# Mamba layer: delta from one Softplus pass of ScalarE in place of nine passes on three engines

## The edit

Before, ScalarE made |x|, relu(x), relu(|x| - 4.85), exp(-|x|), a square and a logarithm for each channel block; VectorE made a product from them and picked it by a mask where |x| is large; GpSimd added relu(x). Now one ScalarE pass with the function Softplus reads the bank and writes `delta`. It is done in two visits, at slots 23 and 25, of two channel blocks each; each visit loads the table of Softplus ahead of its passes and the table of Exp and Tanh behind them. The matmuls of blocks 2 and 3 move from slots 26 and 28 to slot 24. What waited for `picked` waits for `delta_ready`, which ScalarE now signals. The loads of the last group's gate weights get buffers of their own.

```diff
@@ -297,10 +296,7 @@
         bc = sb("bc", [2 * NS, GT])
         bT = sb("bT", [P, QT, NS])
         hv = hand.part["hv"].rearrange("p (r t) -> p r t", r=2)
-        ab = hand.part["abs_log"].rearrange("p (r t) -> p r t", r=2)
-        sq = sb("square", [P, GT])
-        small = sb("small", [P, GT], BF16)
-        square_bias, small_bias = sb("square_bias", [P, 1]), sb("small_bias", [P, 1])
+        late_wg, late_wh = sb("late_wg", [P, GT]), sb("late_wh", [P, GT // 2])
         ud = sb("skip", [P, 2, GT])
         delta = sb("delta", [P, DELTA_RING, GT])
         du = sb("du", [P, 2, GT])
@@ -352,7 +348,7 @@
         PE_Z, ACT_Z, DVE_Z = (2, 14, 16, 18), (3, 15, 17, 19), (3, 15, 17, 19)
         PE_DT, ACT_DT, PE_BC, ACT_BC = (12, 14), 16, (16, 18), 20
         PE_TURN_B, ACT_TURN_B = 20, 20
-        PE_DELTA, ACT_DELTA, ACT_LOG, DVE_DELTA, POOL_DELTA = (20, 22, 26, 28), (21, 23, 26, 29), (22, 25, 27, 30), (23, 25, 27, 31), (23, 25, 27, 31)
+        PE_DELTA, ACT_DELTA = (20, 22, 24, 24), (23, 25)
         POOL_DU, PE_DU, ACT_DU = {0: 25, 1: 27}, {0: 28, 1: 30}, {0: 28, 1: 30}
         POOL_DU_OWN, PE_DU_OWN, ACT_DU_OWN = {2: 0, 3: 3}, {2: 4, 3: 8}, {2: 5, 3: 9}
         POOL_BIAS = 4
@@ -528,7 +523,7 @@
 
                     pe.wait_ge(gated, k + 1)
                     if c == 0:
-                        pe.wait_ge(picked, 4 * (i + 1) + 4)
+                        pe.wait_ge(delta_ready, 4 * (i + 1) + 4)
                     if c == 1:
                         if i:
                             pe.wait_ge(sc_added, i)
@@ -553,7 +548,7 @@
 
                         pe.wait_ge(back_copied, 4 * (g - 2) + 3)
                     elif e == 1 and g:
-                        pe.wait_ge(picked, 4 * g)
+                        pe.wait_ge(delta_ready, 4 * g)
                     if e >= 2 and g:
 
                         pe.wait_ge(duT_copied, 4 * (g - 1) + e + 1)
@@ -604,8 +599,9 @@
                             last = nc.tensor.matmul(bank_r[0:2 * NS, :], w_x[:, c, RANK:], u[:, (4 * g + c) % U_RING, :], start=(c == 0), stop=(c == CI - 1))
                         if k:
                             last.then_inc(bc_ready, 1)
-                    if m in PE_DELTA:
-                        c = PE_DELTA.index(m)
+                    for c in range(CI):
+                        if m != PE_DELTA[c]:
+                            continue
                         if c == 0:
                             pe.wait_ge(dt_copied, g + 1)
                             if g:
@@ -614,7 +610,7 @@
                             pe.wait_ge(bT_copied, g + 1)
                         if c >= 2:
 
-                            pe.wait_ge(picked, 4 * g + c - 1)
+                            pe.wait_ge(delta_ready, 4 * g + c - 1)
                         nc.tensor.matmul((bank_p, bank_r)[c % 2][:], w_dt[:, c * P:(c + 1) * P], dtr[:], start=True, stop=True).then_inc(dpre_ready, 1)
                     if m == PE_TURN_B:
 
@@ -625,7 +621,7 @@
                     for c in (0, 1):
                         if m == PE_DU[c]:
                             if c == 0:
-                                pe.wait_ge(picked, 4 * g + 3)
+                                pe.wait_ge(delta_ready, 4 * g + 3)
                             else:
                                 pe.wait_ge(duT_copied, 4 * g + 1)
                             turn_du(4 * g + c, bank_p)
@@ -908,34 +904,16 @@
                             act.wait_ge(diag_ready, 4 * g)
                         nc.scalar.activation(bT[:].rearrange("p q n -> p (q n)"), bank_r[:, 0:QT * NS], ACT.Copy).then_inc(bT_copied, 1)
                     if m in ACT_DELTA:
-                        c = ACT_DELTA.index(m)
-                        k, bank = 4 * g + c, (bank_p, bank_r)[c % 2]
-                        if c == 0:
-                            nc.scalar.preload_act_table_set("natural_log_exp_and_others")
-                        act.wait_ge(dpre_ready, k + 1)
-                        if k >= 2:
-
-                            act.wait_ge(delta_ready, k - 1)
-                        if k >= DELTA_RING:
-
-                            act.wait_ge(du_ready, k - DELTA_RING + 1)
-                        nc.scalar.activation(ab[:, c % 2, :], bank[:], ACT.Abs, bias=b_dt[:, c:c + 1]).then_inc(abs_done, 1)
-                        nc.scalar.activation(delta[:, k % DELTA_RING, :], bank[:], ACT.Relu, bias=b_dt[:, c:c + 1]).then_inc(relu_done, 1)
-                    if m in ACT_LOG:
-                        c = ACT_LOG.index(m)
-                        k, bank = 4 * g + c, (bank_p, bank_r)[c % 2]
-                        act.wait_ge(abs_done, k + 1)
-                        if k:
-
-                            act.wait_ge(picked, k)
-                        nc.scalar.activation(small[:], ab[:, c % 2, :], ACT.Relu, bias=small_bias[:]).then_inc(small_done, 1)
-                        act.wait_ge(relu_done, k + 1)
-                        nc.scalar.activation(bank[:], ab[:, c % 2, :], ACT.Exp, scale=-1.0).then_inc(exp_done, 1)
-                        act.wait_ge(exp_done, k + 1)
-                        nc.scalar.activation(sq[:], bank[:], ACT.Square, scale=3.0 ** -0.5, bias=square_bias[:]).then_inc(square_done, 1)
-                        nc.scalar.activation(ab[:, c % 2, :], bank[:], ACT.Ln, bias=1.0).then_inc(log_done, 1)
-                        if c == CI - 1:
-                            nc.scalar.preload_act_table_set("exp_and_others")
+                        first = 2 * ACT_DELTA.index(m)
+                        nc.scalar.preload_act_table_set("softplus")
+                        for c in (first, first + 1):
+                            k, bank = 4 * g + c, (bank_p, bank_r)[c % 2]
+                            act.wait_ge(dpre_ready, k + 1)
+                            if k >= DELTA_RING:
+
+                                act.wait_ge(du_ready, k - DELTA_RING + 1)
+                            nc.scalar.activation(delta[:, k % DELTA_RING, :], bank[:], ACT.Softplus, bias=b_dt[:, c:c + 1]).then_inc(delta_ready, 1)
+                        nc.scalar.preload_act_table_set("exp_and_others")
                     for c in (0, 1):
                         if m == ACT_DU[c]:
                             copy_du(4 * g + c, bank_p)
@@ -1101,13 +1079,6 @@
                         if j >= 1:
                             ternary.pool(pool, nc, j - 1, m)
                         if g < NG:
-                            if m in POOL_DELTA:
-                                c = POOL_DELTA.index(m)
-                                k = 4 * g + c
-
-                                pool.wait_ge(picked, k + 1)
-                                pool.wait_ge(relu_done, k + 1)
-                                nc.gpsimd.tensor_tensor(delta[:, k % DELTA_RING, :], delta[:, k % DELTA_RING, :], ab[:, c % 2, :], ALU.add).then_inc(delta_ready, 1)
                             for c in (0, 1):
                                 if m == POOL_DU[c]:
                                     multiply_du(4 * g + c)
@@ -1160,18 +1131,6 @@
 
                             dve.wait_ge(skip_scaled, k - U_RING + 1)
                         nc.vector.scalar_tensor_tensor(u[:, k % U_RING, :], bank[:], 1.0, hv[:, k % 2, :], ALU.add, ALU.mult).then_inc(u_ready, 1)
-
-                    if m in DVE_DELTA:
-                        c = DVE_DELTA.index(m)
-                        k, bank = 4 * g + c, (bank_p, bank_r)[c % 2]
-
-                        dve.wait_ge(square_done, k + 1)
-                        dve.wait_ge(log_done, k + 1)
-                        nc.vector.scalar_tensor_tensor(bank[:], sq[:], 13.0 / 16, bank[:], ALU.add, ALU.mult).then_inc(poly_done, 1)
-
-                        dve.wait_ge(poly_done, k + 1)
-                        dve.wait_ge(small_done, k + 1)
-                        nc.vector.copy_predicated(ab[:, c % 2, :], small[:].bitcast(mybir.dt.uint16), bank[:]).then_inc(picked, 1)
 
                 def scan_piece(j, m):
                     if m in DVE_Z:
...
```

More of the change, by code:

```diff
@@ L32 @@
 LN_EPS = 1e-5
-LOG_SMALL = 4.852030263919617
 DI, NS, RANK, KC = 512, 16, 128, 4
@@ L329, in mamba @@
         own_c, own_xT = xg[:, NG % 2], u[:, CI * (NG - 1) % U_RING - 2:CI * (NG - 1) % U_RING]
-        own_wg, own_wh = sq[:].rearrange("p (k d) -> p k d", k=KD), small[:].bitcast(F32).rearrange("p (h d) -> p h d", h=2)
+        own_wg, own_wh = late_wg[:].rearrange("p (k d) -> p k d", k=KD), late_wh[:].rearrange("p (h d) -> p h d", h=2)
         out_of = lambda q: bu[q // 2][:, q % 2 * GT:q % 2 * GT + DM]
@@ L333, in mamba @@
         (in_ready, hv_ready, conv_step, conv_done, th_ready, u_ready, z_ready, tz_ready, zgated, dt_ready, dt_copied, bc_ready, bc_copied, bT_ready, bT_copied,
-         dpre_ready, abs_done, relu_done, exp_done, small_done, square_done, log_done, poly_done, picked, delta_ready, du_ready, duT_ready,
+         dpre_ready, delta_ready, du_ready, duT_ready,
          duT_copied, diag_ready) = sem(
```

(5 more changed lines are left out.)

## The computation

```python
dt, Bm, Cm = jnp.split(x_dbl, [DT_RANK, DT_RANK + D_STATE], axis=-1)
dt = jnp.einsum('blr,dr->bdl', dt, W_dt)
delta = jax.nn.softplus(dt + b_dt[None, :, None])
A = -jnp.exp(A_log)

def step(state, inp):
    d_t, b_t, c_t, u_t = inp
    dA = jnp.exp(d_t[..., None] * A)
    state = dA * state + (d_t * u_t)[..., None] * b_t[:, None, :]
    y_t = jnp.einsum('bdn,bn->bd', state, c_t)
    return (state, y_t)
```

## Baseline

| what | value |
|---|---|
| median of 3 runs (lowest to highest) | 1124.13 us (1123.39 to 1124.76) |
| span of the profiled execution, slowest core (first to last instruction) | 1121.7 us |
| spans of the eight cores | 1115.0 to 1121.7 us |
| TensorE matmul busy | 984.3 us, 88% |
| VectorE busy | 922.7 us, 82% |
| GpSimd busy | 832.5 us, 74% |
| ScalarE busy | 674.4 us, 60% |
| first and last start of a scan | 62.3 and 918.3 us |

### One profiled run, no edit

One profiled execution on the slowest core, in us unless ns is written; L12 is line 12 of the kernel. 1 busy time (PEld: TensorE's weight loads), 2 busy tenths in 40 slices (PEclk: granted clock), 3 DMA queues, 4 the chain that ended last, 5 costly groups with the idle time before them and its releaser, 6 DMA issues. The chain is left out here.

```text
span 1121.7 us, 17415 instructions; the slowest of 8 cores (1115.0 to 1121.7 us)
## 1 busy us (share of the span) xinstructions
PE 984.3 (88%) x6736; PEld 732.3 (65%) x6736; DVE 922.7 (82%) x971; ACT 674.4 (60%) x1111; POOL 832.5 (74%) x509
## 2 busy tenths in 40 slices
PE   4588989998999899999999999999899896898434
PEld 1156757766776687677767776777688685775312
DVE  3278799988998999889889988898998884667886
ACT  2675487568757965786578558856875431433314
POOL 0386699979987998799879978997899882131521
PEclk9788999999999999999999999999999998899757
DMA  5400122023201410150015002400160013410000
GB/s 140 147 5 1 30 96 94 1 59 123 85 1 40 146 43 1 40 180 9 1 40 188 1 1 59 169 11 10 40 202 11 1 48 105 137 39 1 2 0 19
DMA packets 39873, 65.11 MB, mean 58 GB/s; under 512 B 21616, under 2 KB 28528, under 8 KB 35056
## 3 DMA queue, kind: packets, MB, share of 16 engines
q1 hardware_dynamic: 39792, 64.01, 18.4%
HBM read 60.07 MB, written 3.93 MB: 57 GB/s over the span
## 5 line engine op out<-in xcount | busy, mean ns | idle before, releaser
L1030 POOL TENSOR_TENSOR m_h<-m_h,m_c_b 128x1024 f32<-128x1024 f32 x255 | 598.3, 2372 | 89.1 <-DVE m_h L1132 88.9
L1132 DVE TENSOR_TENSOR_SCAN m_h<-arena,m_bu 128x1024 f32<-128x1024 f32 x256 | 571.0, 2270 | 38.9 <-PE m_bu L498 33.2
L840 ACT ACTIVATE arena<-m_delta,m_a_neg 128x504 f32<-128x504 f32 x512 | 335.1, 710 | 49.1 <-DVE m_h L1132 49.0
L498 PE MATMUL m_bu<-arena,m_duT 64*128 64x256 f32 x2048 | 273.9, 401 | 33.6 <-DVE m_h L1132 33.3
L522 PEld LDWEIGHTS m_y<-m_ident,m_h 128*128 128x128 f32 x2048 | 232.1, 142 | 72.7 <-issue 61.7
L522 PE MATMUL m_y<-m_ident,m_h 128*128 128x128 f32 x2048 | 273.2, 277 | 0.1
L498 PEld LDWEIGHTS m_bu<-arena,m_duT 64*128 64x128 f32 x2048 | 186.9, 190 | 91.2 <-DVE m_h L1132 53.3
L1049 POOL TENSOR_TENSOR arena<-m_ident,m_bT 128x1024 f32<-128x1024 f32 x32 | 61.3, 1914 | 19.7 <-ACT m_bT L909 19.7
L576 PE MATMUL m_bank_q<-m_w_in,m_xg 128*128 128x128 f32 x512 | 63.7, 278 | 3.2 <-DVE m_sz L1181 3.2
L576 PEld LDWEIGHTS m_bank_q<-m_w_in,m_xg 128*128 128x128 f32 x512 | 60.7, 194 | 3.8 <-DVE m_sz L1181 3.5
L662 PE MATMUL m_bank_q<-m_w_out,m_sz 128*128 128x256 f32 x224 | 53.0, 379 | 0.0
(11 more groups left out here) (345 smaller groups left out, 1293.6 us busy)
## 6 DMA issues: line engine op xcount, KB each, us to landing
m_c_b<-c_scr SPq DMA_DIRECT2D x32, 1024.0 KB, 6.7
m_xg<-in_xT SPq DMA_DIRECT2D x32, 128.0 KB, 3.4
m_xtok<-in_x SPq DMA_DIRECT2D x8, 512.0 KB, 6.9
m_cg<-in_cT SPq DMA_DIRECT2D x8, 512.0 KB, 6.4
w_ternary<-m_tern_w SPq DMA_DIRECT2D x8, 256.0 KB, 3.1
t_w<-w_ternary SPq DMA_DIRECT2D x2, 1024.0 KB, 8.3
m_w_in<-in_w_in SPq DMA_DIRECT2D x2, 512.0 KB, 6.1
m_tern_w<-in_w_fc SPq DMA_DIRECT2D x4, 256.0 KB, 3.3
```

Source lines behind the costliest of these rows:

```text
L498: last = nc.tensor.matmul(out, duT[rows, k % 3, tau, :], diag[rows, (4 * j + nq) % DIAG_RING, tau], start=True, stop=True)
L840: nc.scalar.activation(dA[:, block_no % DA_RING, :, n, :, 1:], by_tile(delta[:, k % DELTA_RING, :])[:, :, :, 1:], ACT.Exp, scale=a_neg[:, ...
L1030: nc.gpsimd.tensor_tensor(h[:, s % H_RING], h[:, s % H_RING], c_b[:, nq].rearrange("p n (h b t) -> p h b n t", h=2, t=P)[:, half], ALU.mul ...
L1132: nc.vector.tensor_tensor_scan(h[:, s % H_RING].rearrange("p b n t -> p (b n t)"), dA[:, block_no % DA_RING, half * 2:half * 2 + 2].rearra ...
```

## Measured

New time over old: 0.9609, so faster.

The changed kernel ran 0.9609 times as long as the kernel before (95% interval 0.9591 to 0.9627), which is 43.9 us less than 1123.87 us. Its two undisturbed runs took 1078.29 and 1081.71 us; in two more one die ran at a lower granted clock, which lifts the median of all four to 1088.63 us, and they are left out of the ratio. Forecast were 1096 us and a range from 1085 to 1110 us.

A forecast was written before the change was run, and what follows sets the result against it. TensorE was taken to bound the scan stretch, with delta costing time through its waits for scans. 18 us from seven groups plus 10 us at the start made 28 us, to 1096 us; 8 times in 10 between 1085 and 1110 us.

The forecast's parts named there:

- the path (TensorE waiting for scans): Scan stretch: work on delta reaches the path only by making TensorE wait for scans, 23.9 us over seven groups.
- 2.6 of the 3.1 to 3.4 us back in each of the seven groups, 18 us: Groups that have a next one: most of TensorE's missing matmul time per group comes back, 18 us in all.
- The waits of 23.9 us that were spread over seven groups: Scan stretch: TensorE's waits for scans, taken as 3.4 us in each of seven groups.
- A stretch of 107 us: Scan stretch, taken as one group: matmuls busy 103.90 us, the missing 3.1 us all in the 14 us making delta.
- A group cannot fall below its 103.9 us of matmuls.: Scan groups: TensorE keeps every matmul, so 103.9 us is the floor of a group.
- The start, 10 us, the first scan near 52 us.: Ahead of the first scan nothing overlaps the delta chain; first scan moves from 62.25 to near 52 us, 10 us saved.
- ScalarE near 10 us lighter a group.: Each group: some 4 us of ScalarE passes off per block, against one 0.69 us pass and two more 1.28 us loads per group.
- The tail behind the scans, untouched.: After the scans: the change leaves this part as it was, no gain counted.
- The strongest way to the other side, TensorE waiting at slot 24 for Softplus.: Slot 24: TensorE, and exponentials behind table loads, wait over 6 us a group, about 1130 us; slower overall given 0.04.

## Afterwards

### Why the prediction was wrong

The direction and the path (TensorE waiting for scans) were right, the size was not: 28 us were forecast and 43.9 us came, and the time lies below the range of 1085 to 1110 us.

**Main cause of the gain.** In the kernel before, delta took six passes of ScalarE and then two of VectorE for each channel block, and scans stood behind VectorE's two in its program. Once in every steady group VectorE idled 1.76 us for ScalarE's logarithm, worked 1.44 us, and only then scanned, and TensorE, which was the bound, waited for those scans. The matmuls' waits for scans fell from 14.6 to 3.1 us over 500 us of the scan stretch. Taking VectorE's two passes alone out of the kernel before made it 19.8 us faster (ratio 0.9824) and a group 3.0 us shorter, of the 4.3 us that the change gave; taking three of ScalarE's six out as well made it 24.3 us faster (0.9784), with the groups no shorter. Put back on the changed kernel, as idle passes, VectorE's passes alone cost 1.2 us a group and ScalarE's 4.1 us; with VectorE's waiting for ScalarE's, as they had before, they cost 10.0 to 12.5 us, and VectorE then stood idle up to 5.0 us with a scan behind. That is more than the change had gained, as ScalarE also has its new work there, so it shows the mechanism and not its price.

**The step that failed: "2.6 of the 3.1 to 3.4 us back in each of the seven groups, 18 us".** These seven groups gave 32.7 us, 7.1 in the first and 25.6 in the six others, 4.3 us each. The term was too small by some 14.5 us, for three reasons.

- The first group was taken to be like the others, 4.5 us. The waits of 23.9 us that were spread over seven groups were read from 160 us on, where the first group is all but over; the eighth, which has no next one, was in that window. In the first group matmuls waited 10.4 us for scans before and 6.9 after. It gave 7.1 us on the slowest core: matmuls are idle 4.1 us less and busy 3.0 us less, and the granted clock in it is 0.94 before and 0.96 after.
- A wait was priced as its idle time alone, 7.7 us. The matmuls' busy time fell as well, on the mean from 105.5 to 104.2 us a group. In the groups at the full clock it fell by 0.9 us: a run of eight of these matmuls is given 1.13 or 1.14 us and sixteen without a break 2.00, and the waits had broken the runs up. In every second group two waits of 1 us stood ahead of a few microseconds at 1.2 GHz, where eight matmuls took 2.04 us instead of 1.14, and there it fell by 2.0 us. The fall of the clock itself is the smaller part: groups with it took 109.5 us and groups without it 108.9, so it cost some 0.6 us in three groups.
- The idle time was taken too small, 2.3 us. A stretch of 107 us was taken for a group, with 3.1 us of idle matmuls; by the starts of the scans the groups were 108.9 to 109.5 us long and had 3.4 to 3.8 us. After the change 0.6 us is left, so the idle time alone gave 3.0 us a group.

**"A group cannot fall below its 103.9 us of matmuls."** This held, with 104.8 us, though 103.9 us was read from the stretch of 107 us; after the change a group has 104.2 us of matmuls, and this is why it could not give more.

**The start, 10 us, the first scan near 52 us.** It came at 50.9 us instead of 62.3, 11.4 us less. This step was near.

**ScalarE near 10 us lighter a group.** It was 8.5 us (68.1 us in eight groups), with passes of Softplus of 0.69 us and 32 table loads of 1.28 us instead of 16. The six passes had been added up by their lengths, and passes that follow one another overlap by 0.1 us in the profile. The size was near enough and did not matter: in the 14 us around delta ScalarE stayed 98% busy while the matmuls went from 78 to 98%.

**The tail behind the scans, untouched.** It changed by 0.2 us, and the last group, of which the forecast said nothing, by 1.2 us.

**The strongest way to the other side, TensorE waiting at slot 24 for Softplus.** It did not come; no matmul of groups 2 to 8 waited for delta. With twenty more ScalarE passes a group the same matmuls did wait, 0.4 us at a time, so the room at that slot is narrow.

**What stays open.** VectorE's passes and three of ScalarE's together explain 24.3 of the 43.9 us. That kernel's profiled execution is 18.2 us longer than the changed one's: 8.8 us in groups 2 to 7, 1.4 us ahead of them, 5.2 us in group 8 and 2.8 us behind the last scan. The part in group 8 is mostly no gain of the change: with those passes out it took 99.9 us, longer than the 95.9 of the kernel before, and why is not known. In the steady groups TensorE waited 1.8 us for a product that GpSimd, busy without a break there, makes behind its adds, which points to the adds as the next limit. As an idle pass on the changed kernel GpSimd's add cost 0.4 us a steady group and 11.5 us in all; whether it costs the same where delta goes through it was not tried. The moved matmuls, ScalarE's remaining passes and the new buffers for the last group's gate weights were not tried apart either.

### What to carry to other kernels

Where the bound engine waits, look at what stands in the releasing engine's program in front of the instruction that releases it, and at what that in turn waits for: here 1.44 us of passes behind a 1.76 us wait for ScalarE were on the path, while two engines that were 97 and 98% busy beside them stayed so without harm. Price a wait of TensorE above its idle time, by the matmuls behind it, measure a loop's length between two equal events before taking a window for it, and read the first turn of a loop by itself. An idle pass that is to stand for a real one needs the same kinds of sources and the same waits, or it measures something else.

### What the runs showed of the hardware

A VectorE pass of 128x512 with both sources in SBUF took 0.82 to 2.78 us beside GpSimd; each of the 56 ended 0.55 us behind the end of the GpSimd pass that was under way when it began. A multiplication of GpSimd that began during such a pass took 2.80 to 2.83 us instead of 2.36, in all 20 cases. A VectorE pass over the same number of elements with one such source took 0.67 to 0.70 us every time. On this the Trainium skill, "SBUF — State Buffer", section "Who interferes with whom", says that a VectorE instruction with two SBUF inputs contends with a GpSimd instruction that reads SBUF, that the ports they share are an exclusive lock, and that the order of issue decides who is blocked. By that rule, the trace agrees: the pass at 396.77 us ended at 399.50, 0.55 us behind the end of the GpSimd pass at 398.95, and that GpSimd pass, which began at 396.14 while another such VectorE pass, from 394.25 us on, was running, was one of the long ones, 2.81 us.

TensorE's clock fell to 1.2 GHz for a few microseconds in every second group of the kernel before, behind two waits of 1.06 and 1.04 us with 1.1 us of matmuls between them; the groups between, with the same two waits, kept 2.4 GHz. It did not fall in groups 3 to 7 of the kernels whose groups took 106.0 to 106.6 us, with up to 2.1 us of idle matmuls a group, 1.8 us of it in one piece with VectorE's passes and three of ScalarE's out. Nor did it with ScalarE's passes put back, where matmuls were idle 3.6 us a group in six pieces, the longest of 1.02 us. So neither the sum of the idle time nor the length of one wait tells whether the clock falls; what does was not tried.
